# The bias of a recurrent cell: written into PSUM by ScalarE, or added by a matmul with ones

### What does this kernel compute?

```python
def step(h, xt):
    m = jnp.concatenate([xt, h], axis=-1) @ weight + bias   # [64, 512] @ [512, 512] + [512]
    c = jnp.tanh(m[:, units:])
    g = jax.nn.sigmoid(m[:, :units] + 1.0)
    h_new = g * h + (1.0 - g) * c
    return (h_new, h_new)
x = x + scan(step, cond, x over time)
# then per batch: 2 of 4 routed experts, and one shared expert for all,
#   gelu(x @ w1 + b1) @ w2 + b2, widths 256 -> 1024 -> 256
```

### What does the change do?

The bias no longer goes through ScalarE. It is loaded as a tensor of its own, `b0` (128 x 512, of which rows 0 and 1 hold the bias and the others are zero). VectorE adds 1 and halves the first 256 columns, rounds to fp32r, and leaves the rounded value in row 0 and the rest in row 1. The x part of each m begins with one more matmul, of this tile with a tile of ones (256 columns); the first m of a bank starts it. The writes by ScalarE, the four opening matmuls, and their semaphores are gone. TensorE waits for the last tanh of a buffer in place of `seeded`. At the start, `small` moves from ScalarE's DMA queue to SyncE's, behind the constants, and `b0` (256 KB) is loaded by ScalarE's queue behind the second half of `w0`.

```diff
 (sync)
-            sp.dma_start(con[:], consts).then_inc(s_con, 16)
+            sp.dma_start(con[:], consts).then_inc(s_par, 16)
+            sp.dma_start(par[:], small).then_inc(s_par, 16)
...
                     sp.wait_ge(wh_split, K)
+                    sp.wait_ge(bias_ready, 1)
                     sp.dma_start(acc[:, :, T // 2:T], x[:, :, T // 2:T]).then_inc(s_x2, 16)
 (scalar)
-            def seed(buf):
-                act.activation(zy[:, 2 * buf:2 * buf + 2].rearrange("p a (m n) -> p (a m) n", m=K),
-                               bias_z.unsqueeze(2).to_broadcast([P, 2 * K, QT * B]), ACT.Copy).then_inc(seeded, 1)
...
-                if i % QT == QT - 1:
-                    act.wait_ge(tanh_done, s + 1)
-                    seed(buf)
...
-            act.dma_start(par[:], small).then_inc(s_par, 16)
             act.dma_start(raw_w0[:, K:2 * K], w0[...]).then_inc(s_w0, 16)
+            act.dma_start(raw_b0, b0).then_inc(s_b0, 16)
...
-            act.wait_ge(bias_ready, 1)
-            act.wait_ge(opened, 1)
-            seed(0)
             act.wait_ge(s_x0, 16)
...
-            seed(1)
 (vector, between the split of the x weights and that of x)
-            dve.wait_ge(s_par, 16)
-            dve.tensor_scalar(bias_z[:, 0:K], par[:, S_B0:S_B0 + K], 1.0, 0.5, ALU.add, ALU.mult)
-            dve.tensor_copy(bias_z[:, K:2 * K], par[:, S_B0 + K:S_B0 + 2 * K]).then_inc(bias_ready, 1)
...
+            dve.wait_ge(s_b0, 16)
+            dve.wait_ge(s_par, 32)
+            two, low = con[:, C_TWO:C_TWO + 1], con[:, C_LOW:C_LOW + 1]
+            link(dve.tensor_scalar(raw_b0[:, 0:D], raw_b0[:, 0:D], two, 0.5, ALU.add, ALU.mult))
+            link(dve.tensor_copy(bias0, raw_b0))
+            dve.scalar_tensor_tensor(out=bias0, in0=bias0.bitcast(F32), scalar=low, in1=raw_b0,
+                                     op0=ALU.mult, op1=ALU.add).then_inc(bias_ready, 1)
 (tensor)
+                mm(o, bias0[:, c], ones_r, m % 2 == 0)
                 for k in range(K):
...
-            for i in range(2 * K):
-                last = mm(zy[:, i], none[:, 0:P], none[:, 0:512], True, True)
-            last.then_inc(opened, 1)
             pe.wait_ge(wx_split, K)
-            pe.wait_ge(seeded, 1)
+            pe.wait_ge(bias_ready, 1)
...
                         if i % QT == 0:
-                            pe.wait_ge(seeded, 2 * g + 2 + i // QT)
+                            if not (isinstance(g, int) and g == 0 and i == 0):
+                                pe.wait_ge(tanh_done, s)
                             pe.wait_ge(xs_done, s + QT)
```

More of the change, by code:

```diff
@@ L52, with cond_resid_kernel @@
 C_EIGHTS = C_ONES + P
-C_TIE = C_EIGHTS + SLOTS
+C_TWO = C_EIGHTS + SLOTS
+C_LOW = C_TWO + 1
+C_TIE = C_LOW + 1
 C_CUM = C_TIE + E * E
 C_END = C_CUM + (E + 1) * E
-S_B1, S_B2, S_GW, S_TW, S_GB, S_TB, S_B0 = 0, 40, 50, 74, 90, 94, 102
-S_END = 106
-def cond_resid_kernel(nc, x, cond, w0, w_exp, small, consts, out):
+S_B1, S_B2, S_GW, S_TW, S_GB, S_TB = 0, 40, 50, 74, 90, 94
+S_END = 102
+def cond_resid_kernel(nc, x, cond, w0, b0, w_exp, small, consts, out):
     ctx = ExitStack()
@@ L81, in cond_resid_kernel @@
         wx = shared_buf[:, 0:2048].rearrange("p (s k n) -> p s k n", s=2, k=K)
+        bias0 = shared_buf[:, 2048:2560]
+        ones_r = shared_buf[:, 2560:2816]
         y_all = sb("y_all", [P, 1536])
@@ L93, in cond_resid_kernel @@
         raw_w0 = acc[:, 0, 32:64, :].rearrange("p t b -> p (t b)").rearrange("p (k n) -> p k n", n=2 * D)
+        raw_b0 = acc[:, 1, 32:40, :].rearrange("p t b -> p (t b)")
         stage = sb("stage", [P, RING, PIECE])
@@ L107, in cond_resid_kernel @@
         gs = sb("gs", [P, 96])
-        bias_z = gs[:, 82:82 + 2 * K]
         cmp8 = h_r[:, 0, 0:E * SLOTS].rearrange("p (e s) -> p e s", e=E)
@@ L140, in cond_resid_kernel @@
         cmp_w = slot_w[0:B, :]
-        s_cond, s_w0, s_par, s_con, s_x0, s_x1, s_x2, s_out = (
-            sem(n) for n in ("s_cond", "s_w0", "s_par", "s_con", "s_x0", "s_x1", "s_x2", "s_out"))
+        s_cond, s_w0, s_b0, s_par, s_x0, s_x1, s_x2, s_out = (
+            sem(n) for n in ("s_cond", "s_w0", "s_b0", "s_par", "s_x0", "s_x1", "s_x2", "s_out"))
         piece_in = [sem(f"piece_in{i}") for i in range(RING)]
-        wx_hi, wx_split, wh_split, bias_ready, warm_ready = (
-            sem(n) for n in ("wx_hi", "wx_split", "wh_split", "bias_ready", "warm_ready"))
-        opened, seeded = sem("opened"), sem("seeded")
+        wx_hi, wx_split, wh_split, bias_ready, ones_ready = (
+            sem(n) for n in ("wx_hi", "wx_split", "wh_split", "bias_ready", "ones_ready"))
         wh_half, wh_first = sem("wh_half"), sem("wh_first")
@@ L334, in _ @@
             act.dma_start(h_f[:, 0], cond).then_inc(s_cond, 16)
-            act.dma_start(par[:], small).then_inc(s_par, 16)
             act.dma_start(raw_w0[:, K:2 * K], w0[:, K * 2 * D:2 * K * 2 * D].rearrange("p (k n) -> p k n", k=K)).then_inc(s_w0, 16)
-            act.wait_ge(warm_ready, 1)
-            act.activation(gs[:, 64:65], gs[:, 65:66], ACT.Gelu_apprx_tanh)
+            act.dma_start(raw_b0, b0).then_inc(s_b0, 16)
+            act.wait_ge(ones_ready, 1)
+            act.activation(gs[:, 64:65], ones_r[:, 0:1].bitcast(F32), ACT.Gelu_apprx_tanh)
             act.wait_ge(s_cond, 16)
@@ L455, in shared_out @@
                 last.then_inc(y_read, 1)
-            dve.memset(gs[:, 65:66], 0.0).then_inc(warm_ready, 1)
+            dve.memset(ones_r.bitcast(F32), 1.0).then_inc(ones_ready, 1)
             dve.wait_ge(s_cond, 16)
@@ L585, in gather_first @@
                 last.then_inc(gather_done, 1)
-            dve.wait_ge(s_con, 16)
             iota = con[0:B, C_IOTA:C_IOTA + NSLOT]
@@ L757, in _ @@
             y0 = yp
-            pe.wait_ge(seg_done, 1)
-            none = seg[:].rearrange("p s k b -> p (s k b)").bitcast(BF16)
-            for i in range(2 * K):
-                last = mm(zy[:, i], none[:, 0:P], none[:, 0:512], True, True)
-            last.then_inc(opened, 1)
             pe.wait_ge(wx_split, K)
-            pe.wait_ge(seeded, 1)
+            pe.wait_ge(bias_ready, 1)
             pe.wait_ge(x0_done, 1)
@@ L769, in _ @@
             pe.wait_ge(silu_done, 1)
-            pe.wait_ge(s_par, 16)
+            pe.wait_ge(s_par, 32)
             for k in range(K):
@@ L888 @@
     w0 = rows(g["L0_cond_weight"], 2 * K)
+    b0 = np.zeros((P, 2 * D), np.float32)
+    b0[0:2] = g["L0_cond_bias"]
     w1 = list(g[pre + "ew1"]) + [g[pre + "sw1"]]
@@ L897 @@
         b1, b2, rows(g[pre + "gate_w"][:, routed], 3 * K), rows(g[pre + "time_w"][:, both], K),
-        np.broadcast_to(g[pre + "gate_b"][routed], (P, E)), np.broadcast_to(g[pre + "time_b"][both], (P, 2 * E)),
-        rows(g["L0_cond_bias"], 2 * K)], axis=1)
+        np.broadcast_to(g[pre + "gate_b"][routed], (P, E)), np.broadcast_to(g[pre + "time_b"][both], (P, 2 * E))], axis=1)
     consts = np.zeros((P, C_END), np.float32)
@@ L905 @@
     consts[:, C_EIGHTS:C_EIGHTS + SLOTS] = SLOTS * np.arange(SLOTS)
+    consts[0:2, C_TWO] = 1
+    consts[1, C_LOW] = -1
     consts[:, C_TIE:C_TIE + E * E] = (routed[None, :] < routed[:, None]).ravel()
@@ L910 @@
     arrays, args = {}, []
-    for name, a in (("x", x), ("cond", cond), ("w0", w0), ("w_exp", w_exp), ("small", small), ("consts", consts)):
+    for name, a in (("x", x), ("cond", cond), ("w0", w0), ("b0", b0), ("w_exp", w_exp), ("small", small), ("consts", consts)):
         a = np.ascontiguousarray(a)
```

### What does the profiler show before the change?

How to read it: one execution, slowest core, us unless ns; L and a number is a source line. 1 busy time by engine, 2 the same in 40 slices (tenths; PEclk the granted TensorE clock), 3 DMA queues, 4 the chain that set the end, 5 groups by cost and what they waited for, 6 DMA issues and landing times.

```text
span 698.7 us, 17860 instructions
## 1 busy us (share of the span) xinstructions
PE 658.5 (94%) x5980; PEld 577.9 (83%) x5980; DVE 433.6 (62%) x977; ACT 324.9 (47%) x551; POOL 277.1 (40%) x544
## 2 busy tenths in 40 slices
PE   3779999999999999999999999999999999999981
PEld 3668888888888888887788888888889999999980
DVE  4798766666666666677776445544478755555543
ACT  4225443444434333446465444444467555555540
POOL 2577555454545455433544331233213332222200
PEclk9999999999999999999999999999999999999995
DMA  6511200000000000000022000000023000000013
GB/s 230 182 62 62 62 17 2 1 0 0 0 0 0 0 0 0 1 2 1 1 61 61 0 0 0 0 0 0 0 76 120 2 0 0 0 0 0 1 79 161
DMA packets 7892, 20.73 MB, mean 30 GB/s; under 512 B 944, under 2 KB 1200, under 8 KB 7344
## 3 DMA queue, kind: packets, MB, share of 16 engines
q1 hardware_dynamic: 7424, 19.62, 8.2%
q10 hardware_dynamic: 432, 0.64, 0.3%
HBM read 16.07 MB, written 4.19 MB: 29 GB/s over the span
## 4 chain that ended last, share of the span: by engine, by line
PE 83%; DVE 7%; DVEq 4%; issue 3%; DMA 1%; ACT 1%; POOL 0%; ACTq 0%
PE zy L703 51%; PE hp L703 32%; DVEq L623 2%; DVEq L634 1%; DVE acc L629 1%; DVE w_buf L417 1%; DMA acc<-in_w 1%; DVE h_r L424 1%; DVE d_t L436 1%; DVE g_lo L409 1%; DVE acc L646 1%; ACT uc L309 1%; DVE h_b L426 0%; DVE d_t L434 0%; DVE h_b L439 0%
## 5 line engine op out<-in xcount | busy, mean ns | idle before, releaser
L409 DVE TENSOR_TENSOR g_lo<-g_f,g_hi 128x512 fp32r<-128x512 f32 (+2 forms) x200 | 138.8, 694 | 125.3 <-ACT g_hi L326 115.6
L321 ACT ACTIVATE g_f<-hp,par 128x512 f32<-128x512 f32 (+2 forms) x208 | 132.6, 638 | 159.4 <-PE hp L703 150.2
L703 PE MATMUL zy<-g_hi,w_buf 128*128 128x512 f32 (+2 forms) x832 | 201.1, 363 | 0.0
L703 PE MATMUL hp<-shared_buf,w_buf 128*128 (+1 forms) x864 | 187.4, 352 | 0.7 <-issue 0.7
L326 ACT ACTIVATE g_hi<-g_f 128x512 fp32r<-128x512 f32 (+2 forms) x208 | 121.0, 582 | 122.4 <-PE zy L703 122.0
L703 PEld LDWEIGHTS zy<-g_hi,w_buf 128*128 128x128 f32 x832 | 149.4, 188 | 20.1
L703 PEld LDWEIGHTS hp<-shared_buf,w_buf 128*128 128x128 f32 x864 | 150.9, 188 | 16.6 <-issue 1.5
L703 PE MATMUL zy<-g_lo,w_buf 128*128 128x512 f32 (+2 forms) x416 | 117.7, 364 | 2.7 <-DVE g_lo L409 2.6
L703 PEld LDWEIGHTS zy<-h_b,y_all 128*128 128x128 bf16 x3072 | 94.2, 98 | 28.2 <-issue 14.9
L703 PE MATMUL zy<-h_b,y_all 128*128 128x64 bf16 x3072 | 103.4, 193 | 10.3 <-DVE h_b L439 7.0
L703 PE MATMUL hp<-x_hl,w_buf 128*128 (+1 forms) x384 | 99.8, 395 | 0.3 <-POOL x_hl L244 0.3
(11 more groups left out here) (101 smaller groups left out, 422.6 us busy)
## 6 DMA issues: line engine op xcount, KB each, us to landing
stage<-in_w_exp SPq DMA_DIRECT2D x40, 256.0 KB, 2.7
out_y<-acc SPq DMA_DIRECT2D x2, 1376.0 KB, 4.8
acc<-in_x SPq DMA_DIRECT2D x1, 2048.0 KB, 9.2
acc<-in_x SPq DMA_DIRECT2D x1, 1536.0 KB, 10.6
out_y<-acc SPq DMA_DIRECT2D x1, 1344.0 KB, 5.5
acc<-in_w SPq DMA_DIRECT2D x1, 512.0 KB, 4.7
acc<-in_x SPq DMA_DIRECT2D x1, 512.0 KB, 6.7
acc<-in_w ACTq DMA_DIRECT2D x1, 512.0 KB, 7.1
```

The costliest lines, as they stand in the source:

```text
L321: act.activation(g_f[:, j % 2, 0:n], hp[j % 2][:, 0:n], ACT.Gelu_apprx_tanh, bias=par[:, S_B1 + e * NCH + j:S_B1 + e * NCH + j + 1]).then_ ...
L409: dve.tensor_tensor(g_lo[:, j % 2, 0:n], g_f[:, j % 2, 0:n], g_hi[:, j % 2, 0:n].bitcast(F32), ALU.subtract).then_inc(glo_done, 1)
L703: return pe.matmul(out_, lhsT=lhsT, rhs=rhs, start=start, stop=stop, skip_group_check=True)
```

### How fast was the old version?

| what | value |
|---|---|
| median of 3 runs (lowest to highest) | 700.18 us (699.48 to 700.49) |
| the profiled execution's own time | 700.49 us |
| its span in the profile | 698.7 us |
| busy: PE, PEld, DVE, ACT, POOL | 94%, 83%, 62%, 47%, 40% |
| chain that ended last: PE, DVE | 83%, 7% |
| granted TensorE clock, mean | 0.99 |
| bytes moved in the first 16 us | 4.01 MB at 251 GB/s |
| TensorE's waits from 60 us on | DVE g_lo 2.6 us in 3 waits; issue 0.7 us in 2; POOL x_hl 0.3 us in 1 |

### Faster or slower?

Run time went up by 0.94%.

| | median | lowest to highest | runs |
|---|---|---|---|
| before | 700.34 us | 699.48 to 700.67 us | 4 |
| after | 706.69 us | 706.05 to 707.11 us | 4 |

The ratio is 1.0094, 95% interval 1.0081 to 1.0106.

What follows compares the result with a forecast made beforehand. The prediction took TensorE to bound the kernel from step 8 on and VectorE's chain at the start: 700.2 + 6.9 + 0.9 + 1.8 = 709.8 us. It gave 709.6 us, 8 times in 10 between 707.4 and 711.6.

Steps and rivals of the forecast that it cites:

- 52 such steps: From step 8 on, where TensorE sets the time: one extra bias matmul each, 52 x 0.133 = 6.9 us added.
- The x parts of steps 0 to 7: Eight extra matmuls are hidden, since TensorE waits 0.82 us for VectorE before the next step anyway.
- ScalarE's freed time: Bias writes cost ScalarE 1.01 us each but TensorE nothing; taking them away gives nothing back on the path.
- the start, forecast +2.7 us: Before step 0's h part: 1.8 us for VectorE's bias operations and 0.9 us for four matmuls in the first x part.
- the new order of the transfers: At the start: no gain or cost counted; the 256 KB bias transfer should land before the bias operations start.
- The charge for the bias: Three VectorE operations ahead of the last split of x, estimated 0.4, 0.5 and 0.9 us, 1.8 us together.
- The second term of the start: Four extra matmuls in the first x part at its slower pace, 5.46 / 24 = 0.23 us each: 0.9 us.
- The price of one matmul: From step 8 on, each extra 256-column matmul costs 0.133 us, from six x matmuls taking 0.80 us.

### Why the direction was right and the size wrong

**Main cause of the measured outcome.** The kernel became 6.35 us slower because every x part has one more matmul, and from step 8 on TensorE has next to no idle time that could hide it. A step takes 5.07 us in place of 4.96 us; with the bias matmul taken out it takes 4.96 us again, with a second one it takes 5.20 us. 52 such steps at 0.12 us each are 6.2 us, which is also what the chain shows from step 0's h part to the first step without an x part (6.20 us). The x parts of steps 0 to 7 cost nothing: where TensorE waits for VectorE there, the wait shrank by the 0.12 us of the extra matmul (the last one from 0.91 to 0.79 us). All this was foreseen, and so was that ScalarE's freed time (one write of 1.01 us every four steps) buys nothing. TensorE's waits from 60 us on name no ScalarE releaser after the change either.

**Where the size went wrong: the start, forecast +2.7 us, measured -0.7 us.** The forecast charged 1.8 us for preparing the bias on VectorE and 0.9 us for four more matmuls in the first x part, and added both to the old start. It put the new order of the transfers at nothing, without a reason: that is the step that failed. The charge for the bias was right in size: the three operations took 0.37, 0.64 and 0.75 us, one after the other in the chain. But the diff also moved the small parameter tensor (51 KB after the change) off ScalarE's DMA queue, where it had stood ahead of the second half of w0. The landing of w0 had been the longest piece of the chain at the start (7.13 us), and w0 was now there at 6.42 us in place of 8.87 us. These 2.45 us, with the split of its x weights 0.64 us shorter, outweighed the bias. The move had a price too, which the forecast also lacked: the small tensor now landed last, and VectorE waited 0.70 us for it before the first bias operation. So the first matmul started 0.41 us earlier than before, and the h part of step 0 0.74 us earlier. With the small tensor put back ahead of w0 in the changed kernel, w0 was there at 9.20 us, the h part of step 0 started 2.24 us later than before the change (20.71 against 18.47 us), and the kernel took 709.22 us: 8.4 us over the kernel before, inside the forecast range. With the old bias writes and only the new transfer order, the kernel took 698.5 us against 700.32 us before.

**The second term of the start.** The four extra matmuls were charged at the pace of the old first x part, 0.23 us each. In the profiled execution of the changed kernel the first x part has 28 matmuls and took 5.33 us, the old one had 24 and took 5.46 us, so the extra four added nothing: its last ten or so matmuls ran at 0.12 to 0.13 us, while the old ones ran at the slow pace throughout. That was luck of the execution, as far as the traces tell: with the small tensor put back, the 28 matmuls ran at the slow pace to the end and took 6.26 us, 0.80 us over the old 24, which is about the charge.

**The price of one matmul was mis-sized.** The forecast took 0.80 us over six x matmuls as 0.133 us each; it measured 0.12 us, 6.2 us and not 6.9 us over 52 steps. The 0.80 us hold 0.08 us for the seam behind the h part, which is paid once per x part. With two bias matmuls ahead of them the same six took 0.72 us. (The forecast's terms add up to 709.8 us, and it gave 709.6 us without a word on the 0.2 us; nothing hangs on it.)

**What the forecast did not have: the end.** From the first step without an x part to the end of the span, where no bias matmul is left, the two profiled kernels with ScalarE's writes took 394.5 us (698.7 - 304.20, and 696.3 - 301.81). The changed kernel took 396.1 us (705.8 - 309.66), 395.3 us with the small tensor put back (707.9 - 312.62) and 395.2 us with the bias matmul twice (711.1 - 315.89). Some 0.4 us of this is a longer hold of VectorE's sequencer late in the expert stage. The chain (before, then after):

```profile
664.72 3.06 DVEq L634
```

```profile
671.02 3.44 DVEq L632
...
678.46 1.72 PE zy L701 x6
680.18 1.70 PE hp L701 x6
681.88 0.95 PE zy L701 x6
```

In the traces the hold goes with the new preparation of the bias on VectorE and not with the bias matmul. It is 3.44 or 3.45 us in the four kernels with the three operations, also in the one without the matmul, and 3.04 to 3.06 us in the three without them, also in the one that has neither the matmul nor the operations. These two lines are of those two kernels, whose later start comes from their other routing:

```profile
692.30 3.44 DVEq L632
```

```profile
692.04 3.05 DVEq L621
```

Why the sequencer holds longer was not tried and stays open. The hold keeps back `g_lo`, and TensorE's longest wait grows from 1.7 to 2.3 us. Behind this wait the granted clock fell. TensorE by stretches, changed kernel (us from and to, length, busy and matmuls, granted clock, DMA share, GB/s):

```profile
678.00:679.00 1.00, 1.00 (x6) 0.66 0.00 0
679.00:680.00 1.00, 1.00 (x6) 0.50 0.00 0
680.00:681.00 1.00, 1.00 (x5) 0.50 0.00 0
681.00:682.00 1.00, 1.00 (x6) 0.64 0.00 0
```

The rows on either side read 1.00. A clock of 0.50 is 1.2 GHz, and 1.00 is 2.4 GHz. TensorE had waited 2.29 us, up to 676.92 us, and had worked again for some 1.4 us when it fell; twelve matmuls there took 3.42 us, at 0.95 us per six otherwise. With the small tensor put back the wait was 1.88 us and the clock fell as well (0.50 from 680 to 682 us); with the matmul twice the wait was 1.88 us and the clock stayed at 1.00, as it did before the change behind a wait of 1.73 us. From the start of the hold to the end of the span the kernel took 34.0 us before, 34.4 us with the matmul twice (hold, no fall), 34.8 us after the change and 35.0 us with the small tensor put back (hold and fall). The other 0.8 us of the changed kernel's 1.6 us lie ahead of the hold (361.4 against 360.5 us from the first step without an x part to the hold). With the small tensor put back this stretch took 360.3 us and 360.8 us with the matmul twice, so most of these 0.8 us look like a matter of the one execution.

The sum of the two traces then reads: -0.7 us at the start, +6.2 us in the steps, +1.6 us at the end, 7.1 us. By the medians it is 6.35 us, so some 0.7 us of the 7.1 are these two executions; how the medians divide between start and end no trace shows.

### What carries over to other kernels?

Before you add a cost to a chain, look at what the diff does to the longest piece of that chain, above all the order of transfers in a queue: a 51 KB tensor ahead of the one that everything waits for cost 1.8 to 2.5 us here. Then look at what ends last in its place. A matmul added to a stage in which TensorE hardly waits costs its full pace times the number of steps, and the engine that it relieves gives nothing back unless it ended a wait there. Take the pace from inside a run of like matmuls, not from a short group with a seam in it; and where a later stage depends on the data, leave out nothing that it reads, or judge the experiment by the trace of the stage ahead of it.

### What did the runs show of the hardware?

TensorE's pace in the first x part changed within the part and from trace to trace, while the granted clock stood at 1.00 in the rows of every stretch up to 20 us. Timeline of the changed kernel:

```profile
13.98 1.48 PE L701 MATMUL zy<-x_hl,shared_buf 128*128 128x256 f32 x6
15.26 0.41 PE L701 MATMUL zy<-shared_buf 128*128 128x256 f32 x1
...
16.48 0.28 PE L701 MATMUL zy<-shared_buf 128*128 128x256 f32 x1
```

Seven matmuls of 256 columns start within 15.26 - 13.77 = 1.49 us, 0.213 us each, which is 256 columns at 1.2 GHz; the next part took 15.26 to 16.48, and the last 16.48 to 17.40, 0.13 us each, near what they take all through the steps. TensorE had been idle up to 12.14 us and busy since. That the slow pace is the clock at its lower level is read off the pace, not off the clock row; where that row did fall to 0.50, late in the kernel, the pace halved likewise (1.72 us against 0.95 us for six). With `small` put back the part started at 14.19 us and kept the slow pace to its end at 20.4 us; with none of the bias it started at 11.63 us and kept it to its end at 16.9 us. The Trainium skill (TensorE: Matmul & The Clock Gate, Part 1) says that an idle TensorE starts at 1.2 GHz and rises to 2.4 GHz under sustained work, and that the number of slow matmuls differs between runs of the same kernel. The traces agree as far as they go, with one trace for each kernel: the first x part took 4.47 us and 5.31 us for 24 matmuls in the two kernels without a bias matmul, and 5.33 us and 6.26 us for 28 in the changed kernel and with `small` put back. In the kernel before, the four opening matmuls ran from 1.3 to 3.2 us, 9.36 us of idle time followed, and the x part behind it was slow throughout; whether it would have been so without them was not tried.

The landing of w0 depends on more than its place. It took 7.1 and 7.5 us from issue with `small` ahead of it. Without, it took 5.0 to 5.9 us in four traces and 6.7 us in one. The Trainium skill (DMA: Bandwidth & Descriptors, Queues, rings and completion order) says that each DMA engine takes turns between the queues, packet by packet. That fits a transfer that is slowed both by what stands ahead in its queue and by the other queue, but no run here tells the two apart.
